# Two heads' attention scores on the two 64-row halves of TensorE, with Q and K rows built inside SBUF

### Which function is being tuned?

```python
q, k, v = split_heads(layernorm(x) @ Wq.T), split_heads(ctx @ Wk.T), split_heads(ctx @ Wv.T)
scores = where(mask, einsum('bhqd,bhkd->bhqk', q, k) / sqrt(16), -inf)
x = x + merge_heads(softmax(scores) @ v) @ Wo.T
xt = layernorm(x)
gates = softmax(xt @ Wg)                      # the two best of 8 experts for each token
h = gelu(einsum('ecd,edf->ecf', xe, W1) + b1)   # xe: the tokens gathered by expert
ye = einsum('ecf,efd->ecd', h, W2) + b2
x = x + ye[expert 1] * w1 + ye[expert 2] * w2
```

### What was edited?

A head's product now takes 49 rows (high-high, low-high, high-low, one row of ones against the mask), or 51 with the maximum. Even and odd heads of a pair lie on rows 0 to 50 and 64 to 114, and the program alternates between the two. Q and K parts are copied by DMA from SBUF to SBUF into one of two sets, which alternate by batch, so no fill waits for a use; for that the columns of Wq and Wk are reordered once, on ScalarE. VectorE takes the maxima of two heads, in two neighbouring banks, in one instruction. The maxima's rows take four transfers instead of two. The jobs, and the steps at which they stand, are unchanged.

```diff
-LEAD = 6
+NP = NH // 2
+LEAD = 3
-SROWS, TROWS = 96, 98
+ONE, SROWS, TROWS = 3 * DH, 3 * DH + 1, 3 * DH + 3
-        Qs = at("Qs", [TROWS, NG, G, T])
-        Ks = at("Ks", [TROWS, NG, G, T])
+        Qs = at("Qs", [P, 2, NP, T])
+        Ks = at("Ks", [P, 2, NP, T])
...
-            def store_parts(b, half):
...
-            def fill(b, g):
...
+            def stage_q(par, q):
+                for r, part in ((0, Qhi), (DH, Qlo), (2 * DH, Qhi)):
+                    sp.dma_start(Qs[64 * par + r:64 * par + r + DH, q, :, :],
+                                 part[:, par, :]).then_inc(staged_q[par], 16)
+            def stage_k(b, par, q):
+                for r, part in ((0, Khi), (DH, Khi), (2 * DH, Klo)):
+                    sp.dma_start(Ks[64 * par + r:64 * par + r + DH, q, :, :],
+                                 part[:, par, :]).then_inc(staged_k[par], 16)
+                sp.dma_start(Ks[64 * par + ONE:64 * par + ONE + 1, q, :, :],
+                             maskd[b].unsqueeze(0).unsqueeze(1).to_broadcast([1, NP, T])).then_inc(staged_k[par], 16)
-            def put_max(g):
-                i = g % 2
-                sp.dma_start(Qs[96:97, g, :, :], mhi[:, i, :]).then_inc(mrow[g], 16)
-                sp.dma_start(Qs[97:98, g, :, :], mlo[:, i, :]).then_inc(mrow[g], 16)
+            def put_max(g, q):
+                for par in range(2):
+                    for a, part in enumerate((mhi, mlo)):
+                        r = 64 * par + SROWS + a
+                        sp.dma_start(Qs[r:r + 1, q, 2 * g:2 * g + 2, :],
+                                     part[8 * par:8 * par + 8, g % 2, :]).then_inc(mrow[g], 16)
...
-                nc.tensor.matmul(psMax[:, qt, :], Qs[0:SROWS, g, hh, qt * P:(qt + 1) * P].bitcast(F32R),
-                                 Ks[0:SROWS, g, hh, :].bitcast(F32R), start=True, stop=True).then_inc(smax_mm, 1)
+                if qt == 0 and par == 1:
+                    if pair == 0:
+                        for i in range(2):
+                            pe.wait_ge(staged_q[i], QPARTS * (b + 1))
+                            pe.wait_ge(staged_k[i], KPARTS * (b + 1))
+                if par == 1:
+                    wait(pe, max_rd, 4 * (NP * b + pair) + qt - 1)
+                rows = slice(64 * par, 64 * par + SROWS)
+                last = nc.tensor.matmul(psMax[:, 2 * (qt % 2) + par, :],
+                                        Qs[rows, q, pair, qt * P:(qt + 1) * P].bitcast(F32R),
+                                        Ks[rows, q, pair, :].bitcast(F32R), start=True, stop=True)
+                if par == 0:
+                    last.then_inc(smax_mm, 1)
...
-                    scores_t(b, j, 0)
+                    scores_t(b, j, 0, q)
                     if ahead:
-                        scores_max(hb_, h % NH, 0)
-                        scores_max(hb_, h % NH, 1)
-                    scores_t(b, j, 1)
+                        scores_max(pb, pair % NP, qt, 1, pq)
+                    scores_t(b, j, 1, q)
+                    if ahead:
+                        scores_max(pb, pair % NP, qt, 0, pq)
...
-                v.tensor_reduce(negmax[:, g % 2, hh * QT + qt:hh * QT + qt + 1], psMax[:, qt, :], AX, ALU.max,
+                both = negmax[:, g % 2, :].rearrange("p (r c) -> p r c", r=2)
+                v.tensor_reduce(both[:, :, 4 * (pair % 2) + qt], psMax[:, 2 * (qt % 2):2 * (qt % 2) + 2, :], AX, ALU.max,
                                 negate=True).then_inc(max_rd, 1)
...
-            v.memset(Ks[64:98, :, :, :], 1.0)
-            v.memset(Qs[64:96, :, :, :], 0.0).then_inc(vset, 1)
```

More of the change, by code:

```diff
@@ L220, in build @@
         psM = ctx.enter_context(nc.psum_tensor("psM", [P, 512], F32))
-        qd = nc.dram_tensor("qd", [3 * DH + 1, NH, T], F32, kind="Internal").ap()
-        kd = nc.dram_tensor("kd", [NB, 2 * DH + 1, NH, T], F32, kind="Internal").ap()
+        maskd = nc.dram_tensor("maskd", [NB, T], F32, kind="Internal").ap()
         od = nc.dram_tensor("od", [NH, 2 * DH, T], F32, kind="Internal").ap()
@@ L239, in build @@
         vset = sem("vset")
+        by_pairs = sem("by_pairs")
         maskst = sem("maskst")
@@ L249, in build @@
         hi_done = sem("hi_done")
-        filled = [sem(f"filled{g}") for g in range(NG)]
         mrow = [sem(f"mrow{g}") for g in range(NG)]
@@ L259, in build @@
         ot_in = sem("ot_in")
-        stored = [sem(f"stored{i}") for i in range(2)]
+        staged_q = [sem(f"staged_q{i}") for i in range(2)]
+        staged_k = [sem(f"staged_k{i}") for i in range(2)]
         den_in = sem("den_in")
@@ L306, in batches @@
         def batches(eng, body):
[L308 to L312, removed]
+            body(0, FIRST, 0)
+            body(1, MID, 1)
+            with eng.Fori(1, NB // 2 - 1) as i:
+                body(2 * i, MID, 0)
+                body(2 * i + 1, MID, 1)
+            body(NB - 2, MID, 0)
+            body(NB - 1, LAST, 1)
         def tiles(eng, body):
@@ L324, in tiles @@
                 body(t, t % RING, t // RING, t == rounds * RING + 2)
-        FILLS = 16 * 4
-        STORES = 16 * 5
+        QPARTS = 16 * 3
+        KPARTS = 16 * 4
+        MROWS = 16 * 4
         ROWS4 = (lambda b: x[b].rearrange("(t p) d -> p t d", p=P))
@@ L411, in _ @@
             sp.dma_start(mask_u8[:, :], mask).then_inc(wload, 16)
-            sp.dma_start(wq_sb[:, :, :], WqT.rearrange("(k p) n -> p k n", p=P)).then_inc(wload, 16)
+            sp.dma_start(Qlo[:, :, 0:D], WqT.rearrange("(k p) n -> p k n", p=P)).then_inc(wload, 16)
             sp.dma_start(cT[:, :, :], ctxT[0].rearrange("(k p) n -> p k n", p=P)).then_inc(ct_in, 16)
-            for dst, src in ((wk_sb, WkT), (wv_sb, WvT), (wo_sb, WoT), (wg_sb, Wg)):
+            for dst, src in ((Klo[:, :, 0:D], WkT), (wv_sb, WvT), (wo_sb, WoT), (wg_sb, Wg)):
                 sp.dma_start(dst[:, :, :], src.rearrange("(k p) n -> p k n", p=P)).then_inc(wload, 16)
             sp.wait_ge(setup, 1)
-            sp.dma_start(qd[3 * DH].rearrange("h (a n) -> (h a) n", n=NH * T // P),
-                         ones[:, 0:NH * T // P]).then_inc(maskst, 16)
+            sp.dma_start(Qs[ONE:ONE + 1, :, :, :], ones[0:64, :]).then_inc(maskst, 16)
+            sp.dma_start(Qs[64 + ONE:64 + ONE + 1, :, :, :], ones[0:64, :]).then_inc(maskst, 16)
+            sp.dma_start(Ks[SROWS:TROWS, :, :, :], ones[:, :]).then_inc(maskst, 16)
+            sp.dma_start(Ks[64 + SROWS:64 + TROWS, :, :, :], ones[:, :]).then_inc(maskst, 16)
             sp.wait_ge(vset, 1)
-            sp.dma_start(kd[:, 2 * DH, :, :], mask_f[:, :].unsqueeze(1).to_broadcast([NB, NH, T])).then_inc(maskst, 16)
+            sp.dma_start(maskd, mask_f[:, :]).then_inc(maskst, 16)
             sp.wait_ge(job_rd, 2)
@@ L424, in _, with body @@
             load_chunk(0, 1)
+            sp.wait_ge(job_rd, 3)
+            stage_q(0, 0)
+            sp.wait_ge(maskst, 16 * 5)
             sp.wait_ge(job_rd, 4)
[L426 to L429, removed]
+            stage_k(0, 0, 0)
+            sp.wait_ge(job_rd, 5)
+            stage_k(0, 1, 0)
             sp.wait_ge(job_rd, 6)
-            store_parts(0, 1)
-            for g in range(1, NG):
-                fill(0, g)
+            stage_q(1, 0)
             sp.wait_ge(job_rd, 8)
-            put_max(0)
-            def body(b, kind):
+            put_max(0, 0)
+            def body(b, kind, q):
                 num = lambda name: number(b, kind, name)
@@ L447, in body @@
                     out_load(b)
-                    sp.wait_ge(st_mm, 64 * b)
-                    fill(b, 3)
                 if kind != LAST:
@@ L453, in body @@
                 sp.wait_ge(job_rd, num("R1") + 1)
-                put_max(1)
+                put_max(1, q)
                 if kind != FIRST:
@@ L463, in body @@
                 if kind == LAST:
-                    sp.wait_ge(stored[0], STORES * NB)
-                    sp.wait_ge(stored[1], STORES * NB)
+                    for i in range(2):
+                        sp.wait_ge(staged_q[i], QPARTS * NB)
+                        sp.wait_ge(staged_k[i], KPARTS * NB)
+                    sp.sem_inc(sp_step, 1)
                     for i in range(2):
@@ L468, in body @@
                     load_quarters((2,), (0, 1))
+                    sp.wait_ge(st_mm, 64 * b)
+                    load_quarters((0, 1), (0, 1))
+                if kind != LAST:
+                    sp.wait_ge(job_rd, num("Q0n") + 1)
+                    sp.sem_inc(sp_step, 1)
+                    wait(sp, st_mm, 64 * b)
+                    stage_q(0, 1 - q)
+                    sp.wait_ge(job_rd, num("K0n") + 1)
+                    sp.sem_inc(sp_step, 1)
+                    stage_k(b + 1, 0, 1 - q)
                 sp.wait_ge(o_copy, 4 * b + 1)
@@ L471, in body @@
                 if kind != LAST:
-                    sp.wait_ge(job_rd, num("K0n") + 1)
+                    sp.wait_ge(job_rd, num("K1n") + 1)
                     sp.sem_inc(sp_step, 1)
-                    sp.wait_ge(filled[1], FILLS * (b + 1))
```

(114 more changed lines are left out.)

### What did one profiled run look like?

The page is one execution under the profiler, slowest core; times in us unless marked ns, Lnnn a source line. Parts: engine busy times, 40 slices in busy tenths (PEclk is TensorE's granted clock), DMA queues, the critical chain, the costliest instruction groups (busy, mean ns, idle before and its releaser), DMA issues.

```text
span 1385.3 us, 24270 instructions
## 1 busy us (share of the span) xinstructions
PE 1135.2 (82%) x6146; PEld 779.5 (56%) x6147; DVE 780.8 (56%) x1709; ACT 566.1 (41%) x1053; POOL 532.3 (38%) x580
## 2 busy tenths in 40 slices
PE   3477987897889887977897721699999999999996
PEld 1243444353454443543453311588888888888986
DVE  5455655685567555755765314365555555555554
ACT  1045644563556444644555500233333333333332
POOL 3103132341433323314323334354555555555553
PEclk9689897897899978978978855799999999999999
DMA  4728576685785766756848874125355334222220
GB/s 150 170 67 238 151 211 198 154 259 157 182 261 139 217 197 148 243 177 166 257 118 271 328 273 169 24 40 145 82 129 120 77 93 101 37 36 38 37 38 5
DMA packets 91645, 204.51 MB, mean 148 GB/s; under 512 B 17680, under 2 KB 44824, under 8 KB 85144
## 3 DMA queue, kind: packets, MB, share of 16 engines
q1 hardware_dynamic: 69768, 171.25, 42.4%
q0 software_dynamic: 20544, 27.57, 10.0%
q10 hardware_dynamic: 1296, 5.24, 1.0%
HBM read 121.93 MB, written 82.48 MB: 148 GB/s over the span
## 4 chain that ended last, share of the span: by engine, by line
PE 61%; DMA 16%; DVE 11%; issue 5%; DVEq 3%; SPq 2%; ACT 1%; POOL 1%; POOLq 0%; ACTq 0%
PE psMax L730 14%; PE psT L707 12%; DMA Qs<-mlo 10%; PE psT L567 8%; PE psO L577 7%; PE psMax L558 6%; DVE negmax L896 4%; PE psMax L718 4%; PE psM L597 3%; PE psM L618 2%; PE psM L629 2%; DVEq L1164 1%; DMA Ks<-kd 1%; PE psM L603 1%; DMA rdend<-rden 1%
## 5 line engine op out<-in xcount | busy, mean ns | idle before, releaser
L896 DVE TENSOR_REDUCE negmax<-psMax 128x1 f32<-128x512 f32 x512 | 329.3, 681 | 191.7 <-PE psMax L558 190.7
L774 ACT ACTIVATE probs<-psT 128x512 f32<-128x512 f32 x512 | 296.7, 600 | 285.1 <-PE psT L567 273.4
L567 PE MATMUL psT<-Qs,Ks 98*128 98x512 f32 x512 | 254.4, 503 | 94.9 <-DMA Qs<-mlo 91.1
L567 PEld LDWEIGHTS psT<-Qs,Ks 98*128 98x128 f32 x512 | 106.1, 208 | 227.0 <-ACT probs L774 79.9
L707 PE MATMUL psT<-Ws,XT 128*128 x852 | 229.8, 405 | 2.5 <-DVE XT L1168 1.3
L730 PE MATMUL psMax<-Ws,hT 128*128 x1704 | 221.8, 285 | 8.5 <-DVE hT L1180 8.5
L730 PEld LDWEIGHTS psMax<-Ws,hT 128*128 128x128 f32 x1704 | 208.4, 188 | 11.7 <-issue 11.7
L558 PE MATMUL psMax<-Ks,Qs 96*128 96x512 f32 x512 | 185.3, 448 | 20.9 <-DMA Ks<-kd 15.8
L864 ACT CAST hT<-psMax 128x512 fp32r<-128x512 f32 x142 | 76.3, 589 | 229.1 <-PE psMax L718 229.1
L707 PEld LDWEIGHTS psT<-Ws,XT 128*128 128x128 f32 x852 | 151.6, 190 | 29.5 <-issue 3.1
L577 PE MATMUL psO<-probs,V 128*32 128x512 f32 x1024 | 161.8, 709 | 0.9 <-ACT probs L774 0.9
(11 more groups left out here) (151 smaller groups left out, 1034.4 us busy)
## 6 DMA issues: line engine op xcount, KB each, us to landing
raw<-W SPq DMA_DIRECT2D x32, 512.0 KB, 7.4
wparts<-whi SPq DMA_DIRECT2D x32, 512.0 KB, 4.5
wparts<-wlo SPq DMA_DIRECT2D x32, 512.0 KB, 5.9
Ws<-wparts SPq DMA_DIRECT2D x16, 1024.0 KB, 11.4
Ws<-wparts SPq DMA_DIRECT2D x32, 512.0 KB, 4.0
Qs<-qd SPq DMA_DIRECT2D x32, 264.0 KB
Ks<-kd SPq DMA_DIRECT2D x32, 264.0 KB
qd<-Qhi SPq DMA_DIRECT2D x32, 256.0 KB
```

What stands on the lines that cost most here:

```text
L567: nc.tensor.matmul(psT[:, hh % 2, :], Ks[0:TROWS, g, hh, kt * P:(kt + 1) * P].bitcast(F32R), Qs[0:TROWS, g, hh, :].bitcast(F32R), start=Tr ...
L774: nc.scalar.activation(probs[:, j % 2, hh, :], psT[:, hh % 2, :], ACT.Exp, scale=SCALE).then_inc(exp_rd, 1)
L896: v.tensor_reduce(negmax[:, g % 2, hh * QT + qt:hh * QT + qt + 1], psMax[:, qt, :], AX, ALU.max, negate=True).then_inc(max_rd, 1)
```

### How fast was the old version?

| what | value |
| --- | --- |
| time, median of three (lowest, highest) | 1402.63 us (1397.23, 1407.95) |
| span of the profiled execution, an execution of its own | 1385.3 us |
| TensorE busy | 1135.2 us (82%) |
| TensorE weight loads busy | 779.5 us (56%) |
| VectorE busy | 780.8 us (56%) |
| ScalarE busy | 566.1 us (41%) |
| GpSimd busy | 532.3 us (38%) |
| moved by DMA | 204.51 MB |

### What was predicted before the run?

The prediction took TensorE to bound the attention stage, with most idle time a wait for the row of maxima. Sum: 1403 - 90 - 40 + 20 - 5, about 1288; predicted 1290 us, 1220 to 1365 eight times in ten.

### Did it help?

Run time went up by 2.9%.

The changed kernel took 1438.05 us (median of four, 1430.57 to 1445.75), against 1400.54 us for the kernel before (median of four): ratio 1.0286, 95% interval 1.0221 to 1.0350. It is slower, by some 38 us. The profiled execution after has a span of 1440.4 us; that before had 1385.3 us, so the two traces lie 55 us apart.

What follows compares the result with a forecast made beforehand.

Steps and rivals of the forecast that it cites:

- the fills through HBM go: Attention stage: some 4 MB of HBM reads per batch (3.6 MB net) vanish, so the maxima's rows should land sooner.
- 40 us saved: Attention stage: 40 of the 91 us that TensorE waits for the row of maxima before the transposed scores.
- 20 us for all new waits: Attention stage: 20 us added, with shorter steps, four transfers replacing two, and the next batch's staging awaited whole.
- 90 us saved by the overlap of the halves: Score matmuls in attention: neighbours on different halves and banks overlap; at best 120 us in all, taken as 90.
- The strongest way to a slower time: Attention: halves don't overlap, clock falls further in waits, 16-row staging holds each batch 5 us more; about 1430 us.
- A slower time: Whole kernel: chance of the change making it slower, 0.07.
- The start: Kernel start: sheds two large memsets and a trip through HBM, perhaps 5 us saved.
- The experts' stage: Expert stage, 500 us: doesn't change.

### Why was the prediction wrong?

The forecast was 1290 us, a gain of 8%; the kernel became 2.9% slower, 1438 against 1400 us.

**The main cause is that the new staging writes each 256 KB into only 16 partitions, which fills the DMA engines for some 18 us a batch while TensorE waits for something that is caught in it.** With the same transfers, in the same order and under the same waits, written to 128 partitions instead, the kernel took 1321 us; with no staging from the third batch on, 1328 us. The width of the destination is thus worth 117 us by the medians, 124 us by the ratios to the kernel before. In each batch but the last TensorE stood idle for some 10 us until the third group's row of maxima had landed, in most for 3 to 6 us more behind a weight chunk, and worked at the lower clock after that (0.72 of full speed from 400 to 410 us). From the packet records of the trace, 2 KB packets of SyncE's queue took 202 ns in the mean after and 98 ns with the wide destination. Of the 13,407 in 500 us, 7,680 belong to staging (60 transfers of 128); with the 118 ns that the others take without staging, some 265 ns are left for a staged one, an estimate, and 128 x 265 / 16 = 2.1 us of all sixteen engines for each transfer; nine of them stand ahead of the third row. The Trainium skill, "SBUF — State Buffer", section "Door 1: The DMA port swizzle", has DMA bandwidth depend on how many of 16 ports the partitions reach, at 27.2 GB/s each; by its bit formula 16 neighbouring rows reach four, 109 GB/s, or 2.4 us for 256 KB as an estimate from that page. The trace's 2.1 us is near it, and the run with 128 partitions agrees.

**The step that failed: the fills through HBM go, so the rows of maxima land sooner, with 40 us saved and 20 us for all new waits, that for the staging among them.** It counted bytes. The bytes did go (204.51 to 175.03 MB), but SyncE's queue kept the engines busy as long: 42.4% of 1385 us before, 41.7% of 1440 after, 587 and 601 us. By comparison with kernels that leave the staging out, the way through HBM cost some 94 us and the way inside SBUF 110 to 113. Moreover the four fills a batch were spread over it and awaited one by one, while the new staging comes in one heap and is awaited whole. Of the three rows a batch on the chain that ended last, two do land sooner, in 3 to 5.5 us instead of 7 to 13; the third, behind the heap, takes 18, so that the waits for rows came to 100 us instead of 91. Waits of 45 us for the exponential were added, 28 of them behind weight chunks caught in the same heap.

**Order alone isn't the cause.** With the third row issued ahead of the heap its wait was gone, but the next batch's first score waited 20 us for the staging, and the kernel took 1469 us. With the rows on ScalarE's queue that row still took over 10 us, a weight chunk that ScalarE needs before it took as long again, and the kernel took 1494 us. The heap has to pass between the keys' projection and the next batch's first score, and in each of the three places that were tried something waited for it.

**The second step that failed: 90 us saved by the overlap of the halves.** The halves do overlap: four score matmuls of half a step take 0.66 us at the full clock where four in a row took 0.95, so a third is saved and not half. (The Trainium skill, "TensorE: Matmul & The Clock Gate", Part 3, tells of matmuls on distinct row groups as running concurrently; the trace agrees, short of the ideal.) But no time came of it: with staging left out of both, the changed kernel took 1328 us and the kernel before 1308. TensorE was busy for as long per step in both, 4.46 and 4.47 us (425.1 us for 381 transposed scores against 460.3 us for 412, from 200 to 700 us, four to a step). At the full clock the overlap would save 0.58 us a step by the two durations, an estimate; but the granted clock was 0.81 here, and 0.94 in the denser kernel before. A step's shorter products don't shorten the way from a row's last maximum to its use. What the overlap is worth by itself stays open: a run that swapped the order of two of the four matmuls, meant to prevent it, only changed which two ran together.

**The rest of the change costs 20 us by itself, the overlap included.** With staging left out of both, the kernel before takes 1308 us and the changed one 1328. In the traces the eighth batch alone makes 16 us of difference: the change put six loads of expert weights of 1 MB ahead of that batch's third row, where two had stood, and the row took 16.5 us. The second to the seventh batch make 19 us, the first gives 14 back. In the waits from 200 to 700 us the difference is in those for rows (38 against 14 us) and for the exponential (21 against 7). Four issues of about 0.65 us for a row instead of two of 0.58, and maxima that come in pairs of 1.22 us instead of singles of 0.68, both lengthen that way; none of these was tried alone.

**What was right.** The strongest way to a slower time was put at 1430 us, with three parts: no overlap, a lower clock in the waits, staging into 16 rows that holds each batch up by 5 us. The staging held batches up, by 18 us and not 5, and the clock fell; the overlap was there. So it was right in two of its parts, and that its 1430 us lie near the measured 1438 is in part luck. A slower time had been given 7%. The start, counted at 5 us, gave more: in the traces the first transposed score came at 70 us instead of 78 and the first batch ended 10 us earlier, which was lost by the end of the third. The experts' stage was unchanged, as forecast.

In sum, by ratios to the kernel before: staging 0.081 for 0.067, 20 us lost, and 0.0145, 20 us, for the rest; together 0.0286, 40 us by the ratio and 38 by the medians.

### What carries over to other kernels?

Price a transfer by the time that it holds the DMA engines, which the destination's partitions decide beside the bytes: a 2 KB packet to 16 partitions held an engine nearly three times as long (265 ns, an estimate) as one with the staging spread to 128 (98 ns). Before restaging data to make a matmul's rows denser, leave the restaging out of the old and of the new kernel in a trial run: the two prices (94 and 113 us here) say whether the new layout can pay. Where idle time ends with a chain of small transfers, don't count shorter matmuls as time saved: here TensorE's busy time per step stayed at 4.5 us. And look at what stands ahead of such a transfer in every stage, the last batch too: behind six weight loads there, the row took nearly as long as behind a batch's staging (16.5 against 18 us).

### What did the runs show of the hardware?

- A transfer within SBUF isn't slow as such: 256 KB from 128 partitions to 128 landed in 5.1 to 5.7 us (median, amid other traffic), to 16 partitions in 15 to 16 us.
- Full engines delay other queues: a row of 4 KB parts issued by ScalarE, without staging ahead of it on its own queue, took 10.5 to 11.9 us in the staging's stretch, and 5.7 to 6.3 us for the next row of the same batch, outside it.
- The issue of a small row transfer took 0.62 to 1.1 us of SyncE, and 0.63 us or more of ScalarE (0.63 to 0.64 us in the median, 3.6 us at most); a batch has sixteen of them after, 10 us.
- Two score matmuls on different 64-row halves start 3 to 7 ns apart in the median and four take 0.67 us at the full clock, whichever two are neighbours in the program: with the program order even, even, odd, odd, the third started ahead of the second (7 and 339 ns after the first).
